# The relu of a message group in two halves, with the message update waiting for each half

## Chip, cores and metric

One core of one Trainium2 chip runs the kernel. The metric is the device time of one execution in microseconds (us). In this text PE is TensorE, ACT is ScalarE, DVE is VectorE, POOL is GpSimd and SP is SyncE.

## What is computed

One layer of a graph network over 50,000 nodes with 128 features each and 25,000 edges sorted by their target, in float32:

```python
em = jnp.concatenate([x[src], x[dst]], axis=-1)
em = jax.nn.relu(layer_norm(em @ msg_w + msg_b, msg_g, msg_beta))
em = em * edge_weights[:, None]
msgs = jax.ops.segment_sum(em, dst, num_segments=num_nodes)
counts = jax.ops.segment_sum(ones, dst, num_segments=num_nodes)
messages = msgs / (counts + 1e-08) * valid          # valid: counts > 0
gate = jax.nn.sigmoid(x @ gate_w + gate_b)
combined = jnp.concatenate([x, messages], axis=-1)
h_new = jax.nn.relu(layer_norm(combined @ upd_w + upd_b, upd_g, upd_beta))
out = layernorm(x + gate * h_new + (1.0 - gate) * x)
```

## The kernel before

The edges are cut into 49 groups of 512 (T = 4 tiles of P = 128), the nodes into 98 blocks of 512, taken in 49 pairs. Each engine has its own program, written out by hand as a list of steps; engines meet only through semaphores. A step of the main walk (`walk(step, ...)`, from step 0 on) holds the work of one edge group g and of one pair of node blocks k that lags some steps behind. The groups 0 to 2 are done ahead of the walk, in the head; the groups 3 to 48, 46 in number, are done inside it.

An edge group goes through these stations:

- POOL gathers the rows of both ends (`pair_rows`, eight indirect DMAs).
- PE transposes them into the PSUM banks `ps_xs` and `ps_xd` (`src_transposes`, `dst_transposes`, both L743), and ACT copies them to SBUF (`xsT` L537, `xdT` L542).
- PE multiplies by the message weights into `ps_z` (`message`, L760 and L762). ACT squares and sums (`z_squares`, L547) and forms the reciprocal root (L553, L557); DVE scales (`z_norm`, `zn`, L1067).
- PE transposes the four scaled tiles back into `ps_xs` (`message_transposes`, L769) and counts `zn_back` up.
- ACT applies gamma, beta and relu to the whole bank with one instruction of 512 columns (`emT_of`, L562): `scale` and `bias` are both columns of 128 values in SBUF, one per partition. It counts `emT_ready` up by one.
- PE waits for `emT_ready` once and multiplies the four tiles by the message half of the update weights into `ps_z` (`message_update`, L775). This is called one step later than `message_transposes`, so g is the group of the step before.
- DVE scales by the edge weight into `msg_rows` (`rows`, L1074), and SP stores them in DRAM.

A node block takes `xT` (L568), the gate and update matmuls (`first_update` and `other_update`, L793 and L795, two tiles each), `squares` of each half (L573), `gates` (L589), `u_ln` (L594), `u_rstd` (L599), `first_norms` and `other_norms` (`un`, L606, four instructions of 128 columns, `scale` a column), transposes (L810), `hT` (L619, a relu of 512 columns with scale and bias as columns, as in `emT`), transposes back (L817), and then DVE.

The order of PE's step about the change is: `back_transposes` (block 0), `dst_transposes`, `message_update` of the group before, `src_transposes`, `first_update` (block 0), `update_transposes` (block 1), `other_update`, `x_transposes`, `message`, and so on; `message_transposes` is its last. `first_update` waits, in `update` L791, until the first half of the `un` of the block before has been read out of `ps_u` (`un_ready`).

The order of ACT's step about the change is: the four `squares` of block 1, `emT`, `u_ln`, `gates`; then the next step begins with `u_rstd`, `xT` (block 0), four `un`, `xsT`, `xdT`, `squares` (block 0, first half).

ACT does its instructions in this written order: an instruction that waits holds back everything written behind it, and so does an instruction that is longer.

Of the kernel before, what the change touches and what calls it, by code (L numbers as in the profile page):

```python
# [7 lines left out]
ACT = mybir.ActivationFunctionType  # L8
# [5 lines left out]
P = 128  # L14
# [47 lines left out]
def gnn_kernel(nc, x, src, dst, edge_weight, msg_w, msg_b, msg_g, msg_beta,  # L62
# [19 lines left out]
    with ExitStack() as ctx:  # L82
        def sb(name, shape, dt=F32):
            return ctx.enter_context(nc.sbuf_tensor(name, shape, dt))

        def psum(name):
            return ctx.enter_context(nc.psum_tensor(name, [P, 512], F32))
# [20 lines left out]
        columns = sb("columns", [P, 4])  # L108
# [16 lines left out]
        emT = [sb(f"emT{s}", [P, 512]) for s in range(2)]  # L125
# [29 lines left out]
        ps_xs = psum("ps_xs")  # L155
# [79 lines left out]
        def walk_sem(name):  # L235
            walk_sems.append(sem(name))
            return walk_sems[-1]
# [12 lines left out]
        xsT_ready, xdT_ready, z_ln_ready, z_rstd_ready, emT_ready = (  # L250
            walk_sem("xsT_ready"), walk_sem("xdT_ready"), walk_sem("z_ln_ready"), walk_sem("z_rstd_ready"),
            walk_sem("emT_ready"))
# [13 lines left out]
        def wait(eng, semaphore, value):  # L266

            if not (isinstance(value, int) and value <= 0):
                eng.wait_ge(semaphore, value)
# [246 lines left out]
        def _(act):  # L516
# [42 lines left out]
            def emT_of(g):  # L559
                act.wait_ge(zn_back, g.at(1, 1))  # L560
                wait(act, mup_done, g.at(1, -1))
                nc.scalar.activation(emT[g.c % 2][:], ps_xs[:], ACT.Relu, bias=columns[:, 1:2],  # L562
                                     scale=columns[:, 0:1]).then_inc(emT_ready, 1)

            def xT_of(k, b):
                act.wait_ge(x_in, k.at(2, b + 1))
# [71 lines left out]
            def whole_edge(g):  # L638
                to_rstd(g)
                emT_of(g)  # L640
# [6 lines left out]
            def step(at):  # L647
                node(u_rstd_of, at, 4, 1)
                node(xT_of, at, 3, 0)
                node(first_norms, at, 4, 1)  # L650
                node(other_norms, at, 4, 1)
                edge(xsT_of, at, 0)
                edge(xdT_of, at, 0)
                node(first_squares, at, 3, 0)
                node(y_ln_of, at, 5, 1)
                node(hT_of, at, 4, 1)
                node(y_rstd_of, at, 5, 1)
                node(other_squares, at, 3, 0)
                node(xT_of, at, 3, 1)
                node(gates, at, 3, 0)  # L660
                node(u_ln_of, at, 3, 0)
                node(u_rstd_of, at, 3, 0)
                node(first_norms, at, 3, 0)
                node(other_norms, at, 3, 0)
                edge(z_squares, at, 0)
                node(y_ln_of, at, 4, 0)
                edge(z_ln_of, at, 0)
                node(y_rstd_of, at, 4, 0)
                edge(z_rstd_of, at, 0)
                node(hT_of, at, 3, 0)  # L670
                node(first_squares, at, 3, 1)
                node(other_squares, at, 3, 1)
                edge(emT_of, at, 0)
                node(u_ln_of, at, 3, 1)
                node(gates, at, 3, 1)
# [12 lines left out]
            with is_general(act):  # L688
                emT_of(Step(2))
                restart(act, 1)  # L690
                all_edges(act, whole_edge)
                restart(act, 2)
                head()
# [4 lines left out]
        def _(pe):  # L698
            def tile(t, j):
                return t[:, j * P:(j + 1) * P]  # L700
# [38 lines left out]
            def pair_side(g, side, bank, rows, landed):  # L739
                s = g.c % len(rows)  # L740
                pe.wait_ge(landed[side][s], g.over(len(rows)).at(16 * T, 16 * T))
                for j in range(T):
                    last = nc.tensor.transpose(tile(bank, j), tile(rows[s], side * T + j), ident)  # L743
                return last

            def src_transposes(g, rows=pair_rows, landed=gathered):
                wait(pe, emT_ready, g.at())
                pair_side(g, 0, ps_xs, rows, landed).then_inc(src_in, 1)

            def dst_transposes(g, rows=pair_rows, landed=gathered):  # L750
# [19 lines left out]
                last.then_inc(zn_back, 1)  # L770

            def message_update(g):
                pe.wait_ge(emT_ready, g.at(1, 1))
                for j in range(T):
                    last = nc.tensor.matmul(tile(ps_z, j), tile(emT[g.c % 2], j), u_msg, start=True, stop=True)  # L775
                last.then_inc(mup_done, 1)

# [42 lines left out]
            def general_edge(g, rows=general_rows, landed=general_gathered):  # L820
                src_transposes(g, rows, landed)
                dst_transposes(g, rows, landed)
                message(g)
                message_transposes(g)
                message_update(g)

            def head():
                for g in range(HEAD - 1):
                    general_edge(Step(g), pair_rows, gathered)
                src_transposes(Step(2))  # L830
                dst_transposes(Step(2))
                message(Step(2))

            def rest_of_head():
                message_transposes(Step(2))
                message_update(Step(2))

            def step(at):
                node(back_transposes, at, 4, 0)
                edge(dst_transposes, at, 0)  # L840
                edge(message_update, at, 1)
                edge(src_transposes, at, 0)
                node(first_update, at, 3, 0)
                node(update_transposes, at, 4, 1)
                node(other_update, at, 3, 0)
                node(x_transposes, at, 3, 1)
                edge(message, at, 0)
                node(back_transposes, at, 4, 1)
                node(first_update, at, 3, 1)
                node(update_transposes, at, 3, 0)  # L850
                node(other_update, at, 3, 1)
                node(x_transposes, at, 2, 0)
                edge(message_transposes, at, 0)
# [437 lines left out]
```

## Time and profile before

| | us |
|---|---|
| median of 3 runs | 595.29 |
| lowest and highest of them | 593.47, 597.51 |
| the profiled execution, its own time | 593.44 |
| span of its trace | 591.6 |

The profile is one execution. Its span runs from the first to the last instruction; 1.8 us of its time lie outside. A start in the timeline is counted from the span's start. Where the timeline merges several alike instructions, the second number is the time from the start of the first to the end of the last.

| engine | busy share of the span |
|---|---|
| PE | 92% |
| ACT | 90% |
| PE's weight loads | 89% |
| DVE | 88% |
| POOL | 64% |

### The profile page before, as it was taken

To read this page: it belongs to the slowest core of one execution; us is meant where nothing else is said; L and a number is where in the kernel's file an instruction comes from. 1 tells how busy PE (TensorE), PEld (TensorE's weight loads), DVE (VectorE), ACT (ScalarE), POOL (GpSimd) and SP (SyncE) were. 2 spreads that over 40 slices of the span, in tenths; PEclk is the share of its full clock that TensorE was granted. 3 is DMA by queue.
4 is the path that set the end of the run, shared out by engine and by line. 5 is a ranking of instruction groups with operands and counts; after the bars stand their busy time and mean duration, and the time that the engine had idled before them with its cause. 6 is when DMAs were issued, how large, how long until landed. Compare 5 with 4: busy or idle time off the path is not lost.

```text
span 591.6 us, 17152 instructions
## 1 busy us (share of the span) xinstructions
PE 545.2 (92%) x4589; PEld 524.0 (89%) x4636; DVE 523.3 (88%) x2406; ACT 532.2 (90%) x2504; POOL 379.4 (64%) x396
## 2 busy tenths in 40 slices
PE   3867999999999999999999999999999999999761
PEld 2657999999999999999999999999999999999660
DVE  5861799999999999999999999999999998899896
ACT  0425999999999999999999999999999999999882
POOL 5777777777777777777777777777777777100000
PEclk9987999999999999999999999999999999999996
DMA  5437588878878889788888887888878978756542
GB/s 123 100 86 185 149 218 218 232 200 226 221 210 226 217 211 236 201 229 218 214 229 213 212 234 201 229 223 208 234 212 215 234 193 211 192 157 185 156 111 71
DMA packets 194236, 115.91 MB, mean 196 GB/s; under 512 B 16141, under 2 KB 187606, under 8 KB 194134
## 3 DMA queue, kind: packets, MB, share of 16 engines
q1 hardware_dynamic: 179008, 87.95, 54.7%
q0 software_dynamic: 12544, 25.72, 18.9%
q10 hardware_dynamic: 2582, 1.08, 0.7%
q8 instruction: 40, 0.66, 0.5%
q14 instruction: 62, 0.51, 0.3%
HBM read 75.73 MB, written 38.97 MB: 194 GB/s over the span
## 4 chain that ended last, share of the span: by engine, by line
PE 64%; ACT 22%; issue 4%; DMA 4%; DVE 3%; POOL 1%; SPq 1%; DVEq 0%; ACTq 0%
PE ps_u L793 11%; PE ps_u L795 10%; PE ps_z L775 7%; PE ps_z L760 6%; PE ps_z L762 5%; ACT squares L573 5%; PE ps_t L810 5%; PE ps_x L783 5%; PE ps_h L817 5%; ACT un L606 4%; ACT hT L619 3%; PE ps_xs L743 3%; PE ps_xs L769 3%; PE ps_xd L743 3%; ACT squares L547 3%
## 5 line engine op out<-in xcount | busy, mean ns | idle before, releaser
L477 POOL DMA_INDIRECT pair_rows<-in_x,gather_idx x384 | 371.5, 967 | 119.2 <-issue 115.1
L793 PE MATMUL ps_u<-u_x_gate,xT 128*128 128x129 f32 x784 | 156.2, 281 | 9.5 <-ACT un L606 6.8
L795 PE MATMUL ps_u<-window,onehot 128*128 128x128 f32 x784 | 151.6, 275 | 0.0
L793 PEld LDWEIGHTS ps_u<-u_x_gate,xT 128*128 128x128 f32 x784 | 119.0, 192 | 13.6 <-issue 7.7
L795 PEld LDWEIGHTS ps_u<-window,onehot 128*128 128x128 f32 x784 | 119.5, 193 | 0.0
L606 ACT ACTIVATE un<-ps_u,u_rstd 128x128 f32<-128x128 f32 x392 | 112.8, 378 | 1.7
L573 ACT ACTIVATE squares<-ps_u 128x128 f32<-128x128 f32 x392 | 109.3, 308 | 4.0 <-PE ps_u L795 3.9
L1148 DVE TENSOR_SCALAR out_rows<-y,y_small,y_rstd 128x128 f32<-128x128 f32 x392 | 109.4, 354 | 3.5 <-ACT y_rstd L629 3.5
L1096 DVE SCALAR_TENSOR_TENSOR y<-ps_h,gate_small,x_rows 128x128 f32<-128x128 f32 x392 | 109.8, 343 | 0.8 <-issue 0.8
L573 ACT ACTIVATION_READ_ACCUMULATOR squares<-ps_u 128x1 f32 x392 | 91.7, 239 | 0.0
L1103 DVE BATCH_NORM_STATS2 y_stats<-y 128x6 f32<-128x128 f32 x392 | 85.0, 281 | 0.0
L619 ACT ACTIVATE hT<-ps_t,columns 128x512 f32<-128x512 f32 x98 | 78.4, 800 | 2.7 <-PE ps_t L810 2.7
L760 PE MATMUL ps_z<-weights,xsT 128*128 128x128 f32 x392 | 75.7, 275 | 4.4 <-DVE msg_rows L1075 2.0
L1082 DVE SCALAR_TENSOR_TENSOR onehot<-window,const_in 128x512 f32<-128x512 f32 x98 | 72.8, 743 | 5.4 <-DMA window<-rows_scratch 5.0
L762 PE MATMUL ps_z<-weights,xdT 128*128 128x128 f32 x392 | 75.8, 275 | 0.0
L760 PEld LDWEIGHTS ps_z<-weights,xsT 128*128 128x128 f32 x392 | 63.2, 191 | 1.8
L568 ACT COPY xT<-ps_x 128x512 f32<-128x512 f32 x98 | 60.9, 621 | 3.0 <-PE ps_x L783 3.0
L775 PEld LDWEIGHTS ps_z<-weights,emT 128*128 128x128 f32 x392 | 49.0, 196 | 14.3 <-ACT emT L562 14.3
L775 PE MATMUL ps_z<-weights,emT 128*128 128x128 f32 x392 | 58.5, 294 | 2.9 <-ACT emT L562 2.2
L810 PE MATMUL ps_t<-const_in,un 128*128 128x128 f32 x392 | 58.9, 273 | 2.0 <-ACT un L606 2.0
L817 PE MATMUL ps_h<-const_in,hT 128*128 128x128 f32 x392 | 59.4, 274 | 0.9 <-ACT hT L619 0.9
L547 ACT ACTIVATE squares<-ps_z 128x128 f32<-128x128 f32 x196 | 52.4, 305 | 8.1 <-PE ps_z L762 8.1
(135 smaller groups left out, 1010.4 us busy)
## 6 DMA issues: line engine op xcount, KB each, us to landing
x_rows<-in_x SPq DMA_DIRECT2D x98, 256.0 KB
out<-out_rows SPq DMA_DIRECT2D x98, 256.0 KB
window<-rows_scratch SPq DMA_DIRECT2D x196, 112.9 KB
rows_scratch<-msg_rows SPq DMA_DIRECT2D x49, 258.0 KB
pair_rows<-in_x,gather_idx POOLq DMA_INDIRECT x384
const_in<-in_constants ACTq DMA_DIRECT2D x1, 570.0 KB
rows_scratch<-pad_rows SPq DMA_DIRECT2D x5, 64.5 KB, 3.8
const_in<-in_constants SPq DMA_DIRECT2D x1, 320.0 KB, 4.1
```

Source lines behind the costliest of these rows:

```text
L477: return nc.gpsimd.indirect_dma_start(rows[:, j * P:(j + 1) * P], None, x, bass.IndirectOffsetOnAxis(ap=offsets, axis=0))
L573: last = nc.scalar.activation(squares[:, b, j * P:(j + 1) * P], u_tile(j, P), ACT.Square, accum_out=u_square[b][:, j:j + 1])
L606: last = nc.scalar.activation(un[b][:, j * P:(j + 1) * P], u_tile(j, P), ACT.Copy, scale=u_rstd[b][:, j:j + 1])
L619: nc.scalar.activation(hT[b][:], ps_t[:], ACT.Relu, bias=columns[:, 3:4], scale=columns[:, 2:3]).then_inc(hT_ready, 1)
L760: nc.tensor.matmul(tile(ps_z, j), tile(xsT[g.c % 2], j), w_src, start=False, stop=False, skip_group_check=True)
L762: last = nc.tensor.matmul(tile(ps_z, j), tile(xdT[g.c % 2], j), w_dst, start=False, stop=True, skip_group_check=True)
L775: last = nc.tensor.matmul(tile(ps_z, j), tile(emT[g.c % 2], j), u_msg, start=True, stop=True)
L793: nc.tensor.matmul(u_tile(j, ROW), tile(xT[b], j), u_x_gate[:], start=True, stop=False, skip_group_check=True)
L795: last = nc.tensor.matmul(u_tile(j, P), tile(onehot[b], j), window[slot][:, j * ROW:j * ROW + P], start=False, stop=True, skip_group_check ...
L817: last = nc.tensor.transpose(tile(ps_h, j), tile(hT[b], j), ident)
L1096: last = v.scalar_tensor_tensor(y[b][:, cols], ps_h[:, cols], gates[:, 1, j:j + 1], x_rows[2 * (k.c % 2) + b][:, cols], ALU.mult, ALU.add)
L1148: last = v.tensor_scalar(out_rows[b][:, cols], y[b][:, cols], y_small[b][:, 5, j:j + 1], y_rstd[b][:, j:j + 1], ALU.subtract, ALU.mult)
```

## The change

`emT_of` issues two relu instructions of 256 columns each in the place of one of 512, with the same scale and bias, and each counts `emT_ready` up by one: the semaphore now goes up by two for each group. `message_update` waits for the first count ahead of its tiles 0 and 1, and for the second ahead of its tiles 2 and 3. `src_transposes`, which writes `ps_xs` again, waits for both counts of the group before. Nothing else is changed: same buffers, same order of the stations on each engine.

```diff
             def emT_of(g):
                 act.wait_ge(zn_back, g.at(1, 1))
                 wait(act, mup_done, g.at(1, -1))
-                nc.scalar.activation(emT[g.c % 2][:], ps_xs[:], ACT.Relu, bias=columns[:, 1:2],
-                                     scale=columns[:, 0:1]).then_inc(emT_ready, 1)
+                for a in range(2):
+                    half = slice(a * 2 * P, (a + 1) * 2 * P)
+                    nc.scalar.activation(emT[g.c % 2][:, half], ps_xs[:, half], ACT.Relu, bias=columns[:, 1:2],
+                                         scale=columns[:, 0:1]).then_inc(emT_ready, 1)
...
             def src_transposes(g, rows=pair_rows, landed=gathered):
-                wait(pe, emT_ready, g.at())
+                wait(pe, emT_ready, g.at(2))
                 pair_side(g, 0, ps_xs, rows, landed).then_inc(src_in, 1)
...
             def message_update(g):
-                pe.wait_ge(emT_ready, g.at(1, 1))
                 for j in range(T):
+                    if j % 2 == 0:
+                        pe.wait_ge(emT_ready, g.at(2, j // 2 + 1))
                     last = nc.tensor.matmul(tile(ps_z, j), tile(emT[g.c % 2], j), u_msg, start=True, stop=True)
                 last.then_inc(mup_done, 1)
```

## Rows read from the trace of the kernel before

**Rows 1.** The page, part 1 (busy us, share, instructions) and part 4 (chain).

```profile
PE 545.2 (92%) x4589; PEld 524.0 (89%) x4636; DVE 523.3 (88%) x2406; ACT 532.2 (90%) x2504; POOL 379.4 (64%) x396
PE 64%; ACT 22%; issue 4%; DMA 4%; DVE 3%; POOL 1%; SPq 1%; DVEq 0%; ACTq 0%
```

**Rows 2.** Busy time by windows: the steady part of the walk, 83.1 to 481.3.

```profile
core 0: us, PE busy (x) PEld busy (x) DVE busy (x) ACT busy (x) POOL busy (x), PEclk, DMA share, GB/s
83.10:481.30 398.20, 395.66 (x3406) 385.36 (x3442) 374.06 (x1740) 395.72 (x1890) 302.02 (x314) 1.00 0.84 219
```

**Rows 3.** The waits from 61 to 547: in total, times, longest, in us.

```profile
DVE msg_rows L1074 <- PE ps_z L775: 16.8, 36, 2.2
PEld ps_z L775 <- ACT emT L562: 11.4, 45, 0.3
...
ACT squares L573 <- PE ps_u L795: 0.8, 1, 0.8
```

**Rows 4.** Line L562 alone: duration ns min/median/max, first and last start.

```profile
L562 ACT ACTIVATE emT<-ps_xs,columns x49: 777/797/802, 23.9 to 547.0; 128x512 f32<-128x512 f32 x49
```

**Rows 5.** Timeline about one relu: start us, us, engine, line, operation, names, shapes.

```profile
308.50 0.60 PE L769 MATMUL ps_xs<-const_in,zn 128*128 128x128 f32 x4
...
309.04 0.22 ACT L573 ACTIVATION_READ_ACCUMULATOR squares<-ps_u 128x1 f32 x1
309.14 0.80 ACT L562 ACTIVATE emT<-ps_xs,columns 128x512 f32<-128x512 f32 x1
...
309.26 0.47 PEld L743 LDWEIGHTS ps_xd<-const_in,pair_rows 128*128 128x128 f32 x4
...
309.37 0.60 PE L743 MATMUL ps_xd<-const_in,pair_rows 128*128 128x128 f32 x4
309.81 0.21 ACT L594 ACTIVATE u_ln<-u_square 128x4 f32<-128x4 f32 x1
...
309.98 0.97 PEld L775 LDWEIGHTS ps_z<-weights,emT 128*128 128x128 f32 x8 [0.25 <-ACT emT L562]
309.99 1.16 PE L775 MATMUL ps_z<-weights,emT 128*128 128x128 f32 x8
```

**Rows 6.** Timeline of ACT: the start of the next group's relu.

```profile
319.89 0.80 ACT L562 ACTIVATE emT<-ps_xs,columns 128x512 f32<-128x512 f32 x1
```

**Rows 7.** Timeline of ACT a step earlier: a square, its read, two more.

```profile
302.10 0.34 ACT L573 ACTIVATE squares<-ps_u 128x128 f32<-128x128 f32 x1
...
302.26 0.27 ACT L573 ACTIVATION_READ_ACCUMULATOR squares<-ps_u 128x1 f32 x1
...
302.35 0.28 ACT L624 ACTIVATE y_ln<-y_small 128x4 f32<-128x4 f32 x1
...
302.45 0.85 ACT L619 ACTIVATE hT<-ps_t,columns 128x512 f32<-128x512 f32 x1
```

**Rows 8.** Timeline, PE and ACT, the two microseconds behind the relu of rows 5.

```profile
310.64 1.16 ACT L606 ACTIVATE un<-ps_u,u_rstd 128x128 f32<-128x128 f32 x4
...
311.39 0.30 PEld L793 LDWEIGHTS ps_u<-u_x_gate,xT 128*128 128x128 f32 x2
...
311.65 0.62 ACT L537 COPY xsT<-ps_xs 128x512 f32<-128x512 f32 x1
...
312.11 0.65 ACT L542 COPY xdT<-ps_xd 128x512 f32<-128x512 f32 x1
312.17 0.39 PE L795 MATMUL ps_u<-window,onehot 128*128 128x128 f32 x2
...
312.59 0.35 ACT L573 ACTIVATE squares<-ps_u 128x128 f32<-128x128 f32 x1
```

**Rows 9.** Groups of instructions by line: busy us, mean ns, then idle before.

```profile
L606 ACT ACTIVATE un<-ps_u,u_rstd 128x128 f32<-128x128 f32 x392 | 112.8, 378 | 1.7
...
L547 ACT ACTIVATE squares<-ps_z 128x128 f32<-128x128 f32 x196 | 52.4, 305 | 8.1 <-PE ps_z L762 8.1
...
L537 ACT COPY xsT<-ps_xs 128x512 f32<-128x512 f32 x49 | 30.4, 621 | 12.5 <-PE ps_xs L743 12.5
```

## Prediction

> **What bounds the kernel now.** I read the page's busy shares first. They decide nothing: PE 92%, ACT 90%, DVE 88% [rows 1]. The chain that ended last gives PE 64% and ACT 22% [rows 1], which invites the reading that PE is the bound and that any wait of PE is worth taking away. An average over head, walk and tail cannot say that, so I went on to the windows. In the steady part of the walk, 398.20 us long, PE is busy for 395.66, ACT for 395.72 and DVE for 374.06 us, with TensorE's clock granted in full [rows 2]. DVE has 6% to spare; PE and ACT are level.
>
> The list of waits tells these two apart. From 61 to 547 us PE's weight loads wait 45 times for the relu, 11.4 us in all, 0.25 us each. ACT has one wait only in the whole stretch, 0.8 us, for L795 [rows 3]. So PE is stopped once in every step by ACT, and ACT is stopped by nobody.
>
> The timeline shows how close it is. The relu starts at 309.14, 0.10 us after the accumulator read ahead of it. Elsewhere the next ACT instruction starts 0.09 us after such a read (302.26 to 302.35) [rows 5, 7], so at most 0.01 us of it is waiting, although the transposes it needs end only at 309.10 (308.50 + 0.60). The relu ends at 309.94; PE's loads for L743 are through at 309.73 and those for L775 start at 309.98 [rows 5]: this is the stop of 0.25 us. The next relu starts at 319.89 [rows 6], so a step lasts 10.75 us. The second place where ACT is near to PE is the first `squares` of block 0: the matmuls end at 312.56 and it starts at 312.59, 0.48 us after `xdT`, where `xsT` to `xdT` takes 0.46 [rows 8]. That is up to 0.02 us of hidden wait. ACT's own instructions therefore fill some 10.72 to 10.75 us of the 10.75. ACT is the bound, and the 0.25 us at L775 is the slack that PE has because of it.
>
> **The change on ACT.** One instruction of 512 columns goes, two of 256 come. What counts on a full engine is not the duration but the time from one start to the next. For the whole relu this is 0.67 us (309.14 to 309.81) [rows 5]; its duration is 0.797 [rows 4], so it overlaps its follower by 0.13. What a column costs comes from operations of 128 and 512 columns that read no column operand: from start to start 0.16 us for a square (302.10 to 302.26) and 0.46 for a copy (311.65 to 312.11), 0.30 over 384 columns, 0.79 ns each [rows 7, 8]; by durations, 621 less 305 ns over 384, 0.82 ns [rows 9]. With 0.8 ns, a half costs 0.67 - 256 x 0.0008 = 0.465 us from start to start, two cost 0.93, and the change adds 0.26 us of ACT per group. That is the fixed part of a relu with two column operands, 0.67 - 0.41.
>
> No row shows a relu of 256 columns, so I bound it. From below, the second half could cost no more than the cheapest ACTIVATE in the trace, 0.10 us for `y_ln` with 4 columns (302.35 to 302.45) [rows 7]. From above, nothing of its fixed part overlaps: 0.797 - 0.41 = 0.39 us. In between, an `un` has one column operand and takes (1.16 - 0.378) / 3 = 0.26 us at 128 columns [rows 8, 9], which leaves 0.16 fixed. With no operand it is 0.06 (a square), with one 0.16, with two 0.26: the steps are even, and the relu of this kernel is itself the third. I take 0.25 per group.
>
> The Trainium skill (ScalarE: Activation LUTs, section "What ACT_TABLE_LOAD costs") gives an ACTIVATE 186 ns plus 0.833 ns a column, about 93 ns for each pointer operand, and an overlap of about 93 ns with the next. By it the whole relu lasts 798 ns, and the trace agrees (797). A second relu would then add 0.28 us, and 46 of them 12.8 us in place of my 11.5; the overlap seen here is 0.13, which is why I stay with the rows.
>
> **The change on PE.** A half lasts 0.797 - 0.21 = 0.59 us. Its result is there at 0.59 + 0.04 = 0.63 after the relu's start, where PE's loads are free at 0.59 (309.73 - 309.14): the stop shrinks from 0.25 to about 0.04. The second half ends at 0.465 + 0.59 + 0.04 = 1.09; four of the eight loads take half of 0.97, so PE wants it at 0.63 + 0.48 = 1.11, with nothing more to wait for. PE comes out of L775 about 0.2 us earlier. But ACT's `un`, which starts 1.50 us after the relu, now starts 0.25 later. Its first half ends at 1.50 + 0.25 + 0.26 + 0.38 = 2.39, and `first_update` (L793) needs it; its loads started at 2.25 before [rows 8] and can't start before 2.42 or so. So the stop that is taken from L775 comes back at L793, larger: PE arrives at about 2.05 and waits some 0.35 us for `un`.
>
> Does PE then become late for ACT? It is 0.17 us later than now at the first `squares` of block 0, and ACT itself comes 0.25 later, so it finds the matmuls done: its 0.02 us of hidden wait goes too, and I count that as gained. The queue behind L793 (L810, L795, `x_transposes`, `message`) moves by the same 0.17 against ACT's 0.25. Nothing of PE reaches ACT late, and the whole 0.25 stays on the path. DVE has 0.6 us of slack per step, waits for L775 now (16.8 us) [rows 3], and gets its input no later relative to ACT. No DMA is added or moved; what is behind `emT` in ACT's queue is exactly `u_ln`, `gates`, `u_rstd`, `xT` and `un`.
>
> **The sum.** Walk: 46 groups x 0.25 = +11.5 us. Recovered hidden waits: 46 x 0.02 = -0.9. One step of the walk already has ACT waiting 0.8 us for PE, and takes the addition in: -0.3. In the head, three groups: there ACT is idle ahead of the relu, PE waits for it, and the path gets the first half earlier: 3 x 0.2 = -0.6, an estimate from the difference of 0.21 us above. The tail has no edge groups: 0. Total +9.7 us. Against the profiled execution's 593.44 that gives 603.1; that execution is 1.85 below the median of the runs, and on the median it is 595.29 + 9.7 = 605.0.
>
> **The rivals.**
>
> *A, the second instruction is cheap.* Costs 0.10 to 0.17 per group: +2.8 to +6.0 us by the same sum, 598.1 to 601.3. For it: the small ACTIVATEs. Against it: the even steps above, and that `emT` itself has the 0.26. The Trainium skill (Perfetto Trace Analysis, section "Optimizing Scalar/DVE Operations") prices the per-instruction overhead of ScalarE at about 51 ns on PSUM and 93 on SBUF, which over 46 groups would be 2.3 to 4.3 us. Chance 0.09.
>
> *B, ACT has slack that the gaps hide.* Two starts lie within 0.03 to 0.04 us of PE's ends, so ACT might really be held by PE there and have a quarter microsecond to give. Then the two effects cancel: PE's round gets 0.2 shorter, ACT's 0.25 longer, and the time stays at 593 to 598. Against it: the gaps ahead of both starts are only 0.01 to 0.02 over the ordinary ones. Chance 0.05.
>
> *C, PE's stop is the bound (faster).* The place is the load ahead of L775; the price is 0.21 of its 0.25 us, 46 x 0.21 = 9.7 less, 0.6 more in the head: 585. It decides if ACT's own round were under 10.75 - 0.21 - 0.25 = 10.29 us, so that it could run the additional instruction and still keep pace with a faster PE. The chain's 64% for PE speaks for it; ACT's single wait in 486 us speaks against it. Chance 0.03.
>
> *D, dearer than the rows.* The fixed part is paid without overlap (0.39), or the delay at L793 makes PE late for ACT after all: up to 46 x 0.39 - 1.8 = +16, 611. Chance 0.07.
>
> The forecast itself, 0.20 to 0.30 per group and so 602.7 to 607.3, has 0.76.
>
> **How the numbers follow.** A measurement of this kernel tells about 1%, 6 us, from no change; the line is at 601.3. Slower takes the forecast and D, 0.83; within 1% takes A and B, 0.14; faster is C, 0.03. The range leaves out B, C, the lower part of A and the end of D: 600.0 to 609.5.
>
> **What would show it.** In the new trace: a relu half at about 0.59 us, 0.46 from its start to the next; relu to relu 10.98 in the steady walk (10.75 now); ACT still without a wait and its busy share unchanged; the stop at L775 nearly gone, and a new one at L793 behind `un` L606 of 0.3 to 0.4 per step. The prediction is wrong if the period doesn't grow (B), shrinks below 10.75 (C), or if the start-to-start of a half is under 0.42 (A) or over 0.50 (D).

## The result

| | before | after |
|---|---|---|
| median, us | 595.25 | 603.81 |
| lowest and highest | 593.47, 597.51 | 602.87, 605.17 |
| the profiled execution, its own time | 593.44 | 602.87 |
| span of its trace | 591.6 | 601.1 |

The change makes the kernel slower by 1.3%: the ratio is 1.0132, with a 95% interval of 1.0091 to 1.0174. The forecast was 605.0 us in a range of 600.0 to 609.5. The median of before lies between 594.38 and 596.53 us in the comparisons below, since each kernel is compared with runs of before on its own chip. The ratios are those on record, of undisturbed executions alone, and differ from the quotients of the medians by up to 0.004 (here the quotient is 1.0144).

### The profile page after: what moved, and what is told of

It reads as the page before. It is cut to its first block, busy times and chain, and to the rows that moved or that the text cites. A ratio compares the mean times of both kernels' runs of the same rounds, so it can differ in the third digit from the quotient of the medians.

```text
span 601.1 us, 17248 instructions
## 1 busy us (share of the span) xinstructions
PE 545.1 (91%) x4636; PEld 523.0 (87%) x4636; DVE 526.2 (88%) x2406; ACT 543.5 (90%) x2553; POOL 377.1 (63%) x396
## 4 chain that ended last, share of the span: by engine, by line
ACT 69%; PE 13%; issue 9%; DMA 5%; DVE 3%; SPq 1%; DVEq 0%; ACTq 0%
ACT squares L575 15%; ACT un L608 14%; ACT hT L621 10%; ACT squares L547 7%; ACT xT L570 5%; ACT emT L564 5%; DMA window<-rows_scratch 4%; ACT xsT L537 3%; PE ps_u L796 2%; ACT xdT L542 2%; PE ps_u L798 2%; ACT u_rstd L601 2%; ACT gate_exp L591 2%; PE ps_z L764 1%; PE ps_z L762 1%
## 5 line engine op out<-in xcount | busy, mean ns | idle before, releaser
L796 PE MATMUL ps_u<-u_x_gate,xT 128*128 128x129 f32 x784 | 156.1, 281 | 23.8 <-ACT un L608 21.1
L798 PE MATMUL ps_u<-window,onehot 128*128 128x128 f32 x784 | 151.5, 275 | 0.0
L796 PEld LDWEIGHTS ps_u<-u_x_gate,xT 128*128 128x128 f32 x784 | 119.0, 192 | 34.5 <-issue 29.8
L798 PEld LDWEIGHTS ps_u<-window,onehot 128*128 128x128 f32 x784 | 119.3, 192 | 0.0
L608 ACT ACTIVATE un<-ps_u,u_rstd 128x128 f32<-128x128 f32 x392 | 112.5, 377 | 1.6
L575 ACT ACTIVATE squares<-ps_u 128x128 f32<-128x128 f32 x392 | 108.8, 305 | 4.1 <-PE ps_u L798 3.3
L575 ACT ACTIVATION_READ_ACCUMULATOR squares<-ps_u 128x1 f32 x392 | 91.2, 237 | 0.0
L764 PEld LDWEIGHTS ps_z<-weights,xdT 128*128 128x128 f32 x392 | 59.5, 192 | 0.0
L786 PE MATMUL ps_x<-const_in,x_rows 128*128 128x128 f32 x392 | 59.3, 274 | 0.0
```

The costliest lines, as they stand in the source:

```text
L575: last = nc.scalar.activation(squares[:, b, j * P:(j + 1) * P], u_tile(j, P), ACT.Square, accum_out=u_square[b][:, j:j + 1])
L608: last = nc.scalar.activation(un[b][:, j * P:(j + 1) * P], u_tile(j, P), ACT.Copy, scale=u_rstd[b][:, j:j + 1])
L764: last = nc.tensor.matmul(tile(ps_z, j), tile(xdT[g.c % 2], j), w_dst, start=False, stop=True, skip_group_check=True)
L796: nc.tensor.matmul(u_tile(j, ROW), tile(xT[b], j), u_x_gate[:], start=True, stop=False, skip_group_check=True)
L798: last = nc.tensor.matmul(u_tile(j, P), tile(onehot[b], j), window[slot][:, j * ROW:j * ROW + P], start=False, stop=True, skip_group_check ...
```

## The profile after

Lines have moved: L564 is the relu (562 before), L778 the message update (775), L796 and L798 the update matmuls (793, 795), L745 and L771 the transposes of the rows and of the messages (743, 769), L608 `un` (606), L575 the squares of `u` (573). [rows n] behind a view names the rows of before that it is to be set against.

Page, part 1 and the engines of part 4 [rows 1]:

```profile
PE 545.1 (91%) x4636; PEld 523.0 (87%) x4636; DVE 526.2 (88%) x2406; ACT 543.5 (90%) x2553; POOL 377.1 (63%) x396
ACT 69%; PE 13%; issue 9%; DMA 5%; DVE 3%; SPq 1%; DVEq 0%; ACTq 0%
```

ACT has 49 more instructions and 11 us more busy time; PE's work is the same (the weight loads are 4636 in both; of its matmuls 47 have no record in the trace of before). The chain that ended last, which ran over PE for 64% [rows 1], runs over ACT for 69%. That so small a change turns it over fits with two engines that were level: the share is no measure of how much either matters.

Busy time by windows, steady part of the walk [rows 2]:

```profile
81.65:478.72 397.07, 384.84 (x3350) 375.19 (x3349) 366.15 (x1693) 393.66 (x1874) 294.04 (x307) 1.00 0.83 214
```

In the steady part PE had 2.5 us of 398 without work, and now has 12.2 of 397. The clock is granted in full, as before.

The line of the relu [rows 4], then the waits from 59 to 556 us [rows 3]:

```profile
L564 ACT ACTIVATE emT<-ps_xs,columns x98: 554/563/599, 23.5 to 556.3; 128x256 f32<-128x256 f32 x98
```

```profile
PEld ps_u L796 <- issue: 24.2, 45, 1.1
...
PE ps_u L796 <- ACT un L608: 12.2, 41, 0.7
DVE msg_rows L1077 <- PE ps_z L778: 9.7, 32, 2.0
```

The stop of PE behind the relu, 11.4 us before, is gone from the list of the walk. In its place stands a stop at the first update, about once a step, with twice the time: 24.2 us of the loads. `issue` on the loads' row and `un` on the matmuls' row are read here as the same stop, since they stand at the same place in each step.

Timeline about one relu [rows 5, 8], and the start of the next:

```profile
301.47 0.60 PE L771 MATMUL ps_xs<-const_in,zn 128*128 128x128 f32 x4
...
302.00 0.22 ACT L575 ACTIVATION_READ_ACCUMULATOR squares<-ps_u 128x1 f32 x1
302.11 1.02 ACT L564 ACTIVATE emT<-ps_xs,columns 128x256 f32<-128x256 f32 x2
...
302.73 0.98 PEld L778 LDWEIGHTS ps_z<-weights,emT 128*128 128x128 f32 x8
302.78 1.12 PE L778 MATMUL ps_z<-weights,emT 128*128 128x128 f32 x8
303.02 0.20 ACT L596 ACTIVATE u_ln<-u_square 128x4 f32<-128x4 f32 x1
...
303.83 1.16 ACT L608 ACTIVATE un<-ps_u,u_rstd 128x128 f32<-128x128 f32 x4
...
304.59 0.30 PEld L796 LDWEIGHTS ps_u<-u_x_gate,xT 128*128 128x128 f32 x2 [0.49 <-issue]
304.62 0.46 PE L796 MATMUL ps_u<-u_x_gate,xT 128*128 128x129 f32 x2 [0.28 <-ACT un L608]
...
313.09 1.02 ACT L564 ACTIVATE emT<-ps_xs,columns 128x256 f32<-128x256 f32 x2
```

The two halves take ACT from 302.11 to 303.02, 0.91 us, where the whole took 0.67 [rows 5]: 0.24 more. PE starts the message update 0.62 us after the relu's start instead of 0.84: this is what the change is for, and it gets it. Then `un` starts at 1.72 instead of 1.50, and the first update's loads at 2.48 instead of 2.25 [rows 8]. From relu to relu it is 10.98 us, 10.75 before [rows 6].

Where the 9.4 us of the span lie: from the relu of group 3 to that of group 48 before took 61.59 to 547.04, 485.45 us, and after 59.67 to 555.81, 496.14. That is +10.7, of which 45 x 0.22 = 9.9 are the regular step. Ahead of it the changed kernel is 1.9 us shorter, behind it 0.7 longer.

In what follows the step is the median distance of one group's relu from the next group's, over the walk, worked out from the starts of all relus in a trace.

## Experiments: is it ACT's time?

**The halves without the separate waits** (e1): the first half's early use is taken away, ACT's part is kept.

```diff
-                for j in range(T):
-                    if j % 2 == 0:
-                        pe.wait_ge(emT_ready, g.at(2, j // 2 + 1))
+                pe.wait_ge(emT_ready, g.at(2, 2))
+                for j in range(T):
```

> Two relu halves on ACT as in the change, but the message update waits once, for both. Theory (ACT is the bound, the fixed part of the second relu is the whole cost): the same period of 10.98 us in the steady walk as with the change, though PE now stops about 0.5 us at the message update; ratio to before about 1.016 to 1.019, as the head loses its gain. Rival (PE's stop counts, and the separate waits win a part of it back): slower than the change by 0.3 to 0.5 us a step, 617 to 626 us.

Measured: step 11.00 us, 604.21 us, ratio 1.0158 (1.0112 to 1.0204). Waits of its walk, 83 to 481 us:

```profile
DVE msg_rows L1076 <- PE ps_z L777: 19.9, 31, 0.9
PEld ps_z L777 <- ACT emT L564: 18.3, 37, 0.5
```

PE now stops for 0.5 us a step behind the relu, twice as long as in the kernel before, and the step is 0.02 us longer than with the change. The separate waits are worth 0.02 us a step; the second instruction is the cost.

**The whole relu and a small one behind it** (e2): the instruction's fixed part by itself. PE waits for the whole relu alone.

```diff
                 nc.scalar.activation(emT[g.c % 2][:], ps_xs[:], ACT.Relu, bias=columns[:, 1:2],
                                      scale=columns[:, 0:1]).then_inc(emT_ready, 1)
+                nc.scalar.activation(em_spare[:], ps_xs[:, 0:4], ACT.Relu, bias=columns[:, 1:2],
+                                     scale=columns[:, 0:1]).then_inc(emT_ready, 1)
...
-                wait(pe, emT_ready, g.at())
+                wait(pe, emT_ready, g.at(2))
...
-                pe.wait_ge(emT_ready, g.at(1, 1))
+                pe.wait_ge(emT_ready, g.at(2, 1))
```

> One whole relu as before, and behind it a relu of 4 columns with the same two column operands into a spare buffer that nothing reads (work added, none left out). The message update waits for the whole relu alone, so PE sees what it saw before. Theory: the fixed part costs 0.25 us of ACT a group, period 10.98 to 11.00 us, 604 to 606 us. Rival (a small instruction is cheap, 0.10): 10.85 us, 600 us. Rival (PE is the bound, ACT has slack): 595 us.

Measured: step 10.98 us, 607.19 us, ratio 1.0216 (1.017 to 1.0261); its profiled execution took 603.23. Timeline of this kernel:

```profile
303.29 0.78 ACT L563 ACTIVATE emT<-ps_xs,columns 128x512 f32<-128x512 f32 x1
303.96 0.35 ACT L565 ACTIVATE em_spare<-ps_xs,columns 128x4 f32<-128x4 f32 x1
304.12 0.97 PEld L778 LDWEIGHTS ps_z<-weights,emT 128*128 128x128 f32 x8 [0.23 <-ACT emT L563]
...
304.20 0.20 ACT L597 ACTIVATE u_ln<-u_square 128x4 f32<-128x4 f32 x1
```

Four columns cost 0.24 us from start to start (303.96 to 304.20): that is the fixed part, on its own row. PE's stop behind the relu is what it was before (0.23), and still the step is that of the changed kernel. The step is as expected. The median is 1.2 us over the 604 to 606 that I expected, and the profiled execution 0.8 under; against before on the same chip (596.53) the median is +10.7 us, and what I expected comes to +9 to +11.

**Four quarters** (e4), each with its wait:

```diff
-                for a in range(2):
-                    half = slice(a * 2 * P, (a + 1) * 2 * P)
+                for a in range(4):
+                    half = slice(a * P, (a + 1) * P)
...
-                wait(pe, emT_ready, g.at(2))
+                wait(pe, emT_ready, g.at(4))
...
-                    if j % 2 == 0:
-                        pe.wait_ge(emT_ready, g.at(2, j // 2 + 1))
+                    pe.wait_ge(emT_ready, g.at(4, j + 1))
```

> The relu in four instructions of 128 columns, the message update waiting for each. Theory: each additional one costs 0.25 us, so 3 x 0.25 = 0.75 us a group: period 11.48 to 11.50 us, 627 to 630 us. Rival (the change was slower for another reason than the fixed part, such as the wait at the next update): a growth that is not three times that of the halves.

Measured: step 11.48 us, 625.71 us, ratio 1.0513 (1.0447 to 1.0579).

```profile
300.83 1.52 ACT L564 ACTIVATE emT<-ps_xs,columns 128x128 f32<-128x128 f32 x4
302.22 0.23 ACT L596 ACTIVATE u_ln<-u_square 128x4 f32<-128x4 f32 x1
```

1.39 us from the first quarter to `u_ln`, 0.72 over the whole relu's 0.67, 0.24 for each of the three additional instructions. The step grows by 0.73, where three times the halves' growth is 0.66. The cost is near to proportional to the number of additional instructions. The time is 1.3 us under the 627 to 630 that I expected.

**More work for PE** (e3), ahead of the wait of the message update, in the kernel before:

```diff
 def message_update(g):
+    for _ in range(1):
+        nc.tensor.matmul(tile(ps_z, 0), ident, ident, start=True, stop=True)
     pe.wait_ge(emT_ready, g.at(1, 1))
```

> The kernel before, with one additional 128x128 float32 matmul of the identity (two passes, 0.22 us of PE) per group ahead of the wait of the message update, into a tile that the message update overwrites. Theory (PE's 0.25 us there is slack): period 10.75 to 10.77 us, time within 2 us of before. Rival (PE is the bound): +0.22 us a step, 605 us.

Measured: step 10.73 us, 596.65 us beside 596.53, ratio 1.0006 (0.9972 to 1.004). Timeline:

```profile
299.31 0.78 ACT L562 ACTIVATE emT<-ps_xs,columns 128x512 f32<-128x512 f32 x1
...
299.87 0.30 PEld L774 LDWEIGHTS ps_z<-const_in 128*128 128x128 f32 x2
...
300.14 0.97 PEld L777 LDWEIGHTS ps_z<-weights,emT 128*128 128x128 f32 x8
```

The additional matmul fits into the stop, and the message update's loads start 0.83 us after the relu, 0.84 before. PE's stop at this place was slack.

## Experiments: what the columns of scale and bias cost

**The relu without scale and bias**, whole (e8) and in halves (e10):

```diff
-                nc.scalar.activation(emT[g.c % 2][:], ps_xs[:], ACT.Relu, bias=columns[:, 1:2],
-                                     scale=columns[:, 0:1]).then_inc(emT_ready, 1)
+                nc.scalar.activation(emT[g.c % 2][:], ps_xs[:], ACT.Relu).then_inc(emT_ready, 1)
```

This is the edit of e8; e10 takes the same two arguments out of both halves. Both kernels leave out gamma and beta of the message norm.

> The kernel before with the relu in one instruction without scale and bias columns (gamma and beta of the message norm are left out, so the output differs). Theory: each column operand costs ACT about 0.1 us, so the relu is 0.19 us shorter, and PE's stop goes by as much: period 10.56 to 10.58 us, 586 to 587 us. Rival (the operands are free and the fixed part is something else): 10.75 us.

> The changed kernel with both halves of the relu without scale and bias columns (gamma and beta of the message norm are left out, so the output differs), to be set against the whole relu without them (period 10.56 us, 589 us). Theory (the fixed part is mostly the two column operands): the second relu costs 0.05 to 0.07 us, period 10.60 to 10.63 us, 591 to 592 us. Rival (the fixed part does not depend on the operands): 10.79 us, 600 us.

Measured: whole, step 10.56 us, 589.25 us, ratio 0.9919 (0.9889 to 0.995); halves, step 10.63 us, in the longer of two executions. Timelines, first the whole, then the halves:

```profile
305.39 0.60 ACT L562 ACTIVATE emT<-ps_xs 128x512 f32<-128x512 f32 x1
305.88 0.20 ACT L593 ACTIVATE u_ln<-u_square 128x4 f32<-128x4 f32 x1
```

```profile
309.94 0.68 ACT L564 ACTIVATE emT<-ps_xs 128x256 f32<-128x256 f32 x2
310.49 0.23 ACT L595 ACTIVATE u_ln<-u_square 128x4 f32<-128x4 f32 x1
```

Without the columns the whole relu takes 0.49 us from start to start, 0.18 less, and the halves 0.55. The second instruction then costs 0.06 us instead of 0.24: three quarters of the price of this split go with the two column operands. The step's difference of 0.08 is near to it. The times say nothing: the halves ran only twice, 587.22 and 596.05, one of them under and one over the whole relu's 588.6 to 590.22. The whole relu's time came out 2 to 3 us over what I expected at the expected step, as 15 of its 45 steps in the walk were 0.05 to 1.1 us longer than the median. In 83 to 481 us DVE waited 9.8 us for `window` transfers, 1.9 in the kernel before. That a shorter step loses part of its gain to these transfers is not shown: DVE waits 9.5 us for them in e6 too, where the step is 10.98.

## Experiments: how many rounds the relu is in

**A relief for ACT, with the whole relu (e5) and with the halves (e6).** In ACT's list for block 0, `u_rstd` waits for `u_ln` to finish; `gates` is put into that time.

```diff
-                node(gates, at, 3, 0)
                 node(u_ln_of, at, 3, 0)
+                node(gates, at, 3, 0)
                 node(u_rstd_of, at, 3, 0)
```

> The kernel before with ACT's u_ln of block 0 called ahead of its gates, so that gates lies in the time in which u_rstd waits for u_ln: ACT's own round gets 0.16 us shorter (10.60). Theory: ACT is then no longer the bound, and PE's round through the relu (transposes, relu, message update) takes over at 10.72 to 10.74 us, so nearly nothing is won: 594 to 595 us. Rival (PE's round has more room): period 10.60 us, 588 us. Rival (ACT's round isn't what sets the time): no change at all and no new wait of ACT.

> The changed kernel with the same swap. Theory: the halves take the relu out of PE's round, and ACT's round is 10.98 - 0.16 = 10.82 us, the bound: 597 to 598 us, slower than the swap with the whole relu by 0.08 us a step. Rival (with ACT relieved, PE's stop counts and the halves win): period under 10.72 us, faster than the swap with the whole relu.

Measured: whole, step 10.73 us, 593.38 us beside 594.38, ratio 0.9985 (0.9962 to 1.0008), as expected. A round here is a path from one instruction over others, each waiting for the one before, back to the same instruction of the next step; no step can be shorter than its longest round. Halves: step 10.98 us, 603.83 us, ratio 1.0162 (1.0131 to 1.0194). Here I expected 10.82 and 597 to 598 us, and the swap gave nothing. Timeline with the halves, ACT and one row of PE:

```profile
302.11 0.20 ACT L557 ACTIVATE z_rstd<-z_ln 128x4 f32<-128x4 f32 x1
302.28 0.78 ACT L621 ACTIVATE hT<-ps_t,columns 128x512 f32<-128x512 f32 x1
...
303.41 0.60 PE L771 MATMUL ps_xs<-const_in,zn 128*128 128x128 f32 x4
303.87 0.23 ACT L575 ACTIVATION_READ_ACCUMULATOR squares<-ps_u 128x1 f32 x1
304.05 1.02 ACT L564 ACTIVATE emT<-ps_xs,columns 128x256 f32<-128x256 f32 x2
```

ACT now has two gaps in its list: `hT` starts 0.17 us after `z_rstd` and the relu 0.18 us after the read ahead of it, where 0.11 and 0.09 are the ordinary distances. Both wait for PE. So there is a second round, which goes through both engines: relu, `un`, PE's first update, all of PE's step to the message transposes, relu. It holds the halves at 10.98 us on its own, even with ACT relieved.

This round can be measured in every trace, and it held the kernel before as well. In before, in the changed kernel and in e6 the relu starts 0.04 us after the end of the message transposes (303.41 + 0.60 to 304.05 here), and the loads of the first update start 0.11 us after the end of the second `un`. In before these loads stood idle 0.05 us ahead of it, too little to be listed as a stop. Medians over the walk, from the starts of all relus and of all these loads:

| kernel | relu to first update's loads, us | those loads to the next relu, us |
|---|---|---|
| before | 2.26 | 8.50 |
| swap alone (e5) | 2.23 | 8.50 |
| matmul in PE's stop (e3) | 2.24 | 8.50 |
| the change | 2.48 | 8.50 |
| the change and the swap (e6) | 2.48 | 8.50 |
| whole and a small one (e2) | 2.48 | 8.50 |
| halves, one wait (e1) | 2.50 | 8.50 |
| quarters (e4) | 2.98 | 8.50 |
| whole, without columns (e8) | 2.06 | 8.50 |
| halves, without columns (e10) | 2.14 | 8.50 |

The last column is PE's work from the first update to the message transposes, in which its loads stand idle for 0.04 us in all, and it does not move by 0.01 us. All that these edits change in the step is in the column before it: ACT's relu, `u_ln`, `gates`, `u_rstd`, `xT` and two `un`. What the swap shortens is ACT's list for block 0, which lies outside of it. ACT's own round was only just shorter: the relu starts 0.10 us after the read in before and 0.11 with the change, where 0.09 is the least.

**The message transposes earlier on PE**, with the swap (e7), with swap and halves (e9), and alone (e11):

```diff
-                node(x_transposes, at, 2, 0)
                 edge(message_transposes, at, 0)
+                node(x_transposes, at, 2, 0)
```

> The kernel before with the swap on ACT, and on PE the four transposes of x called behind the message transposes in place of ahead of them: the whole relu then runs behind 0.44 us more of PE's work, with no additional instruction. Theory: PE's stop moves to the message transposes (zn is there late by 0.1 to 0.2 us) and is smaller; ACT and PE both at 10.60 to 10.65 us, 588 to 590 us, faster than both kernels. Rival (the stop on zn is as large as the one removed): 10.72 us or more, 594 us.

> The changed kernel with both edits of the version before it (u_ln ahead of gates on ACT, message transposes ahead of the transposes of x on PE). Two rounds held the changed kernel at 10.98 us: ACT's own, and the one from the relu over un, the update and the message transposes back to the relu. Theory (each is longer by the fixed part of the second relu, since both run through it): the move gives the second round room, the swap the first, and the period falls to 10.80 to 10.86 us, 597 to 599 us; that is still 0.15 to 0.2 us a step over the same kernel with the whole relu (10.67). Rival (the separate waits win once ACT has room): at or under 10.67 us.

> The kernel before with the move on PE alone, ACT's order as before. Theory: PE's stop behind the relu is gone, but ACT's own round stays at 10.73 to 10.75 us and sets the time: no change, 594 to 595 us. Rival (PE's stop set the time): 10.6 us, 589 us.

| relu | swap | move | step, us | time, us | ratio to before |
|---|---|---|---|---|---|
| whole | no | no | 10.75 | | 1 |
| whole | yes | no | 10.73 | 593.38 | 0.9985 (0.9962 to 1.0008) |
| whole | no | yes | 10.73 | 593.61 | 0.999 (0.9963 to 1.0018) |
| whole | yes | yes | 10.67 | 589.53 | 0.9924 (0.9899 to 0.9949) |
| halves | no | no | 10.98 | 603.81 | 1.0132 (1.0091 to 1.0174) |
| halves | yes | no | 10.98 | 603.83 | 1.0162 (1.0131 to 1.0194) |
| halves | yes | yes | 10.91 | 601.06 | 1.011 (1.0077 to 1.0143) |

Neither edit wins anything alone, both together do: in the kernel before two rounds are level, and each edit shortens one. In e11 the list of waits from 83 to 481 us has no relu in it, and the relu no longer waits for PE: it starts 0.13 us after the transposes end. But PE's stop is not removed; it stops on `zn` instead:

```profile
DVE msg_rows L1074 <- PE ps_z L775: 11.7, 27, 0.5
PEld ps_xs L769 <- DVE zn L1067: 10.7, 37, 0.4
```

and the time is unchanged. With the swap added (e7) the stop on `zn` is down to 0.9 us in all, which fits with ACT having been late for it. e7 came within the times that I expected, with a step of 10.67 for 10.60 to 10.65. The halves with both edits missed what I expected (10.80 to 10.86 us and 597 to 599). Their ACT shows why:

```profile
310.41 0.21 ACT L557 ACTIVATE z_rstd<-z_ln 128x4 f32<-128x4 f32 x1
310.58 0.78 ACT L621 ACTIVATE hT<-ps_t,columns 128x512 f32<-128x512 f32 x1
...
312.16 0.23 ACT L575 ACTIVATION_READ_ACCUMULATOR squares<-ps_u 128x1 f32 x1
312.26 1.04 ACT L564 ACTIVATE emT<-ps_xs,columns 128x256 f32<-128x256 f32 x2
```

The relu waits no more (0.10), but `hT` still does (0.17): a third round, relu, `un`, first update, PE's transposes of `un`, `hT`, squares, relu. From the first update's loads to the next relu it is 8.41 us in e7 and in e9 alike. The relu's length is in all three rounds, and the halves stay 0.24 us a step behind the whole relu with the same edits.

**The third round opened** (e12): ACT's first squares of block 1 ahead of `hT` of block 0, in the version with whole relu, swap and move.

```diff
-                node(hT_of, at, 3, 0)
                 node(first_squares, at, 3, 1)
+                node(hT_of, at, 3, 0)
```

> The version with the whole relu, the swap and the move, and in addition ACT's first squares of block 1 called ahead of hT of block 0, which waited 0.06 to 0.07 us a step for its transposes. Theory (that wait is the last one in ACT's round, whose own instructions take 10.60 us): period 10.60 to 10.63 us in place of 10.67, 586 to 588 us. Rival (hT is now late for PE's transposes back, and PE waits as much): 10.67 us or more, 589 to 592 us.

Measured: step 10.59 us, 586.79 us beside 595.03, ratio 0.988 (0.9846 to 0.9914). It is faster than both kernels, by 1.2% against before, and bears out the third round for the whole relu: the way from the first update's loads to the relu is down to 8.33 us. The same edit with the halves was not run. It has no additional instruction; each of its three edits is a line moved.

## Why the prediction was right, and where it was not

- **The relu's length counts, PE's stop at the message update does not** [rows 2, 3]: right, and shown from both sides, by a matmul put into the stop without a cost (e3), by PE's early start taken away for only 0.02 us a step (e1) and by ACT's cost alone (e2, e4).
- **"ACT is the bound" and "ACT is stopped by nobody"**: not so in the kernel before. The relu started 0.10 us after the read, and I read that as no wait; but it also started 0.04 us after PE's transposes, and kept just that distance in e5, where it stands 0.09 us late. What held the step was the round through both engines, with ACT's own list within 0.02 us of it. The first half of rival B, that ACT is held by PE there, was right; ACT had no quarter microsecond to give all the same. The forecast came out because the additional instruction lies in both rounds: there is luck in that. Under the reading that ACT's own list was the bound, the swap would have won 0.16 us a step with the halves, and it won none.
- **The fixed part of the relu**: I took 0.25 us from the even steps of operations with none, one and two column operands. It is 0.24 in the row of e2. Without operands it is 0.06, as the square's row had it. By the Trainium skill (ScalarE: Activation LUTs, section "What ACT_TABLE_LOAD costs") it would have been 0.28; the measurement decides for the rows. The overhead of 51 or 93 ns an instruction that I cited for rival A (the Trainium skill, Perfetto Trace Analysis, section "Optimizing Scalar/DVE Operations") is far from it for an instruction with two column operands, and near it for one without. The same section of the Trainium skill says that breaking up instructions may help where ScalarE is not saturated but causes bubbles on other engines. Here it caused one, and was as good as saturated; the first condition is the one that decided.
- **PE**: the stop at the message update went, and one at the first update came, as worked out. I had 0.35 us for it and it is about 0.5 on the loads and 0.3 on the matmuls. A half lasts 0.56 us where I had 0.59, and 0.46 from its start to the next as worked out.
- **The step that failed** is "nothing of PE reaches ACT late, the whole 0.25 stays on ACT's path". I let the first update's loads come 0.17 us later against ACT's 0.25, and counted 0.02 us a step as recovered. They come 0.22 to 0.23 later, as much as `un` does: their distance to the end of `un` is 0.11 us in both kernels, and I had 0.03 for it. At the relu PE is even a little late: 0.11 us after the read (302.00 to 302.11), 0.10 before. The 0.02 that I took from `xdT` to `squares` was no wait: that distance stayed at 0.48 in the changed kernel, so it is the ordinary one. The step grew by 0.22 where I had 0.23: the smaller fixed part and the wait that was not recovered cancel. It did not matter for the sum, since the second round is longer by the same instruction; it did for e6, which I forecast wrongly with the same reasoning. The round that I named for e5, from the relu over the message update, was not the one either: the loads of the first update stood idle 0.05 us for `un` there.
- **The head**: I had -0.6 us. In this pair of traces the third group's relu in the walk comes 1.9 us earlier, but in e2, where PE gets nothing early, it comes 0.9 us earlier too (60.72), and in e5 1.1 (60.52). The head's gain can't be told from its variation.
- **The sum**: +9.7 predicted; the medians differ by 8.6 and the profiled executions by 9.4. By the ratio it is 7.9 us, 5.4 to 10.4.
- **Not tried**: the change with the move alone, which would show whether ACT's own round has 10.98 us too or, as the 0.02 us of waiting at the relu suggest, 10.96; and a matmul added on PE between the first update and the message transposes, which by the second round would cost its full length, unlike that of e3.

## What to carry to other kernels

Before an instruction is split so that a follower can start early, ask through which rounds it runs, from itself over the other engines back to itself. Where it lies in the longest of them, the fixed part of the second instruction (0.24 us here, 0.06 without column operands) is paid in full, and a stop of the follower outside of that round was only slack. To find the round, look in each step for distances from a releaser's end to a start that never change (0.04 and 0.11 us here); a wait can be too short to be listed and still hold the step. Where several rounds are level, an edit that shortens one shows nothing, and only the pair shows a gain. Moving independent work adds no instruction: two moves together won 0.8% here, three 1.2%.

## What the runs showed of the hardware

I had not expected how evenly the fixed part of an ACT instruction adds up by operands: about 0.06, 0.16 and 0.24 us with none, one and two columns, each from the start-to-start time less 0.8 ns a column (a square, `un`, the small relu of e2). Nor had I expected that the column operands of the relu alone are worth 0.8% of this kernel (e8). A float32 matmul of 128x128 that is put into a stop of 0.25 us lengthens neither the step nor, within 0.4%, the time (e3).
